# A two-layer image transformer on one core: wider DRAM rows, another order of the softmax steps, a rebuilt last pass and a predicated mask

## The chip, the core and the metric

The kernel runs on one core of a Trainium2 chip. Its time is the device time of one execution in microseconds (us); a profile is one execution recorded by the hardware. The engines are TensorE (PE, matrix products), VectorE (DVE), ScalarE (ACT), GpSimd (POOL) and SyncE (SP), which here only issues the DMA transfers.

## The reference

64 images of 3x64x64 become 1024 tokens of 256 numbers. With `ln` the normalisation of a token:

```
h = patches @ W + b + pos                         # 16 tokens for each image
h = h + attention0(ln(h))                         # 16 heads of 64, causal among the image's 16 tokens
h = h + quantised_ffn(ln(h))                      # relu(x @ w1 + b1), fp8 grid, @ fp8(w2), fp16 grid
h = h + attention1(ln(h))                         # causal, with a distance term (alibi)
h = h + int8(ln(h)) @ int8(rhs) * both scales     # a scale for each token and each column
```

## The kernel before

The tokens lie in 8 tiles of 128. Two halves of 4 tiles go through each layer, which makes four attention **passes**: 0 and 1 are layer 0, 2 and 3 are layer 1. Every fp32 product of the projections is made of three products of a high and a low part (`split_product`): ACT rounds the high part out of PSUM, and DVE or POOL subtracts it for the low one.

Each engine's program is written out by hand in its own function, and semaphores join them. PE writes into two rings of PSUM: four banks emptied by ACT (`uses_of_a` numbers their uses in order) and two slots emptied by DVE (`uses_of_d`). PE waits for a bank until the use four places earlier is emptied.

A pass works on the 16 heads in four **units** q of four heads:

- PE: `project_v`, `project_qk` (L475), then `scores(p, q)` (L515) into a DVE slot; two or three projections later `attend(p, q)` (L533) multiplies probabilities and values. `out_hi` and `out_lo` (L553, L554, L562) add up the output projection: pairs 0 to 3 after the scores of unit 3, then 4 and 5, then 6 and 7. In passes 0 to 2 projections of the next stage stand between them as filling.
- DVE: `softmax_shift(q)` takes the scores out of PSUM (four pieces of 32 rows, L1123: times `keep` in layer 0, plus alibi in layer 1), adds `masked` in layer 0 (L1131), takes the row maximum (L1133) and subtracts it (L1136). `softmax_finish(q)` waits for ACT's exp (L788), sums (L1142), divides (L1147) and transposes into `pt` (four times L1157), for which `attend` waits.
- ACT empties the banks (L784 v, L770 q, L775 k, L801 o, each o twice: in full and as high part), and does exp in its place in that order.
- POOL subtracts for the low parts of o (`split_o`, L385), raises the variance to -0.5 (`power`, L348), adds the output bias.

The order on DVE in a pass is shift(0), normalise, finish(0), shift(1), finish(1), shift(2), finish(2), shift(3), finish(3). DVE also splits `wo0` in pass 0 (L1062), and after the last unit adds the output to h (L1183), takes the statistics of each token (L937, then six small instructions, L945 to L954).

At the start SP issues the transfers of the list `loads` (L315): the patches in pieces of 256 columns, the patch weights, the biases, then six pieces of the weights of layer 0. The embedding's products follow (L624, L635); the transposes of the first half (L456) stand ahead of its last tile. ACT rounds three weight pieces before these transposes and three behind them (L765); DVE subtracts for each (L1013). The second product of `project_qk(0, 0)` waits for the sixth.

The end: behind `attend(3, 2)` PE turns the quantised rhs (L594, L597); DVE quantises the tokens of the first half behind its last softmax unit (`quantise_tokens`, L977 to L995), PE turns them (L468) and multiplies behind all of pass 3 (`int8_product`, L608). The second half is added to h, normalised, quantised (tiles 4 and 5 on POOL, L368 to L374), turned and multiplied; DVE scales the products (L1003), and POOL and DVE add h (L428, L1246) ahead of four stores.

Of the kernel before, what the change touches and what calls it, by code (L numbers as in the profile page):

```python
# [22 lines left out]
ALU = mybir.AluOpType  # L23
ACT = mybir.ActivationFunctionType
# [5 lines left out]
F32R = mybir.dt.float32r  # L30

# [21 lines left out]
INT8_MAX = 127.0  # L53
HI, LO = 0, 1
# [14 lines left out]
def uses_of_a():  # L69
# [6 lines left out]
    for p in range(PASSES):  # L76
# [5 lines left out]
        order += [(p, "v", 5), *qk(p, 6, 7), (p, "v", 6), (p, "o", 2), (p, "o", 3), (p, "v", 7)]  # L82
        if p < PASSES - 1:
            order += [("x", p, i) for i in range(HT)]
        order += [(p, "o", 4), (p, "o", 5)]
        if p == 1:
            order += [("f", 0, 0), ("f", 0, 1)]
        elif p < PASSES - 1:
            order += qk(p + 1, 0)
        else:  # L90
            order += [("rhs", 0), ("rhs", 1), ("scale", 0), ("scale", 1)]
        order += [(p, "o", 6), (p, "o", 7)]
# [6 lines left out]
        elif p < PASSES - 1:  # L99
            order += qk(p + 1, 1)  # L100
        else:
            order += [("int8", 0, i) for i in range(HT)]
    order += [("int8", 1, i) for i in range(HT)]
# [3 lines left out]
def uses_of_d():  # L107
# [7 lines left out]
    order += [("product", half, s) for half in range(HALVES) for s in range(D_OUT)]  # L115
# [6 lines left out]
def build(nc, t):  # L122

    with ExitStack() as ctx:
# [12 lines left out]
        patches = early[:, 0:KF * TOKENS].rearrange("p (k n) -> p k n", k=KF)  # L137
        tok_w = early[:, KF * TOKENS:KF * (TOKENS + D)].rearrange("p (k n) -> p k n", k=KF)
        tok_bias = sb("tok_bias", [P, D])
        pos = sb("pos", [P, D])  # L140
# [47 lines left out]
        scaled = work[:, 6 * HALF:10 * HALF].rearrange("p (i d) -> p i d", i=TILES)  # L188
# [16 lines left out]
        y = ot[:, 0:4, :].rearrange("p k (i d) -> p (k i) d", d=D)  # L205
        pt = sb("pt", [P, 2, UNIT, HP])
        rowmax = sb("rowmax", [P, UNIT])
# [3 lines left out]
        halves = sb("halves", [P, 4, HT])  # L211
        idle = sb("idle", [P, 1])
        mean = sb("mean", [P, TILES])
# [10 lines left out]
        trec = sb("trec", [P, HT])  # L224

# [15 lines left out]
        xq_ready = sem("xq_ready")  # L241
        var_ready = sem("var_ready")
        rstd_ready = sem("rstd_ready")
        xt_lo = sem("xt_lo")
        o_even = sem("o_even")
        o_lo = sem("o_lo")
# [7 lines left out]
        trec_ready = sem("trec_ready")  # L254
        rounding = sem("rounding")
        y_ready = sem("y_ready")
# [3 lines left out]
        consts = sem("consts")  # L260
        ones_ready = sem("ones_ready")
# [12 lines left out]
        def tiles(s):  # L274

            cols = slice(s * 2 * P, (s + 1) * 2 * P)
            return [(f"patches{s}", patches[:, :, cols], t["patches"][:, :, cols])]

        def first_chunks():

            return [load for k in range(KF) for load in (
                (f"tok_w{k}", tok_w[:, k, :], t["tok_w"][:, k, :]),
                (f"patches0_{k}", patches[:, k, 0:2 * P], t["patches"][:, k, 0:2 * P]))]

        def second_chunks():

            return [(f"patches1_{g}", patches[:, 2 * g:2 * g + 2, 2 * P:4 * P],
                     t["patches"][:, 2 * g:2 * g + 2, 2 * P:4 * P]) for g in range(KF // 2)]

        loads = [  # L290
            *first_chunks(), *second_chunks(),
            ("tok_bias", tok_bias[:, :], t["tok_bias"]), ("pos", pos[:, :], t["pos"]), *tiles(2), *tiles(3),
# [16 lines left out]
        def _(sp):  # L309
# [8 lines left out]
            for i in range(TILES // 2):  # L318
                if i < TILES // 2 - 1:
                    sp.wait_ge(y_ready, 2 * i + 2)  # L320
                else:
                    sp.wait_ge(y_last, 2)
                sp.dma_start(out[:, 2 * i:2 * i + 2, :], y[:, 2 * i:2 * i + 2, :]).then_inc(y_out, 16)
            sp.wait_ge(y_out, 16 * (TILES // 2))

        @block.gpsimd
        def _(pool):
# [11 lines left out]
            pool.wait_ge(loaded["tok_bias"], 16)  # L339
            pool.wait_ge(loaded["pos"], 16)  # L340
            pool.tensor_tensor(tok_bias[:, :], tok_bias[:, :], pos[:, :], ALU.add).then_inc(tokb_ready, 1)
# [21 lines left out]
            def quantise_tokens():  # L363

                x = xn[:, 0:2, :]
                pool.wait_ge(trec_ready, 1)
                for i in range(2):
                    pool.tensor_scalar(xn[:, i, :], xn[:, i, :], trec[:, i:i + 1], MAGIC, ALU.mult, ALU.add)\  # L368
                        .then_inc(rounding, 1)
                pool.wait_ge(rounding, 2)  # L370
                pool.tensor_scalar(x, x, MAGIC + INT8_MAX, MAGIC - INT8_MAX, ALU.min, ALU.max).then_inc(rounding, 1)
                power(8, 1, 2, HT)
                pool.wait_ge(rounding, 3)
                pool.tensor_scalar(xq[:, 0:2, :], x, MAGIC, None, ALU.subtract).then_inc(rounding, 1)  # L374

            def attention(p, normalised):
# [18 lines left out]
                add_bias()  # L395
                split_o(0)
                split_o(1)
                split_o(2)
                split_o(3)
                if p < PASSES - 1:  # L400
                    split_all(p)
                split_o(4)
                split_o(5)
                split_o(6)
                split_o(7)

            power(0, 0)
            power(1, 1)
# [902 lines left out]
```

## Time and profile before

| what | us |
|---|---|
| median of 3 runs (lowest, highest) | 315.71 (314.86, 316.18) |
| the profiled execution | 315.15 |
| its span, first to last instruction | 313.4 |
| busy: PE | 288.8 (92%) |
| busy: DVE | 229.0 (73%) |
| busy: ACT | 156.8 (50%) |
| busy: POOL | 90.3 (29%) |
| mean granted clock of TensorE | 0.971 |

The span is what the timeline covers; the execution's own time has 1.75 us more around it. Busy shares are means over stages: PE is at 90% or more in all but a few fortieths of the span, and at 20 to 50% in the last two. An fp32 product of PE leaves two records, one of rounded parts leaves one.

### The profile page before, as it was taken

To read this page: it belongs to the slowest core of one execution; us is meant where nothing else is said; L and a number is where in the kernel's file an instruction comes from. 1 tells how busy PE (TensorE), PEld (TensorE's weight loads), DVE (VectorE), ACT (ScalarE), POOL (GpSimd) and SP (SyncE) were. 2 spreads that over 40 slices of the span, in tenths; PEclk is the share of its full clock that TensorE was granted. 3 is DMA by queue.
4 is the path that set the end of the run, shared out by engine and by line. 5 is a ranking of instruction groups with operands and counts; after the bars stand their busy time and mean duration, and the time that the engine had idled before them with its cause. 6 is when DMAs were issued, how large, how long until landed. Compare 5 with 4: busy or idle time off the path is not lost.

```text
span 313.4 us, 7807 instructions
## 1 busy us (share of the span) xinstructions
PE 288.8 (92%) x3364; PEld 239.6 (76%) x3364; DVE 229.0 (73%) x456; ACT 156.8 (50%) x270; POOL 90.3 (29%) x99
## 2 busy tenths in 40 slices
PE   8999999998999999999998999999999999988522
PEld 7778778888888788979886777788988778777401
DVE  0069699998449978952687998697807669789495
ACT  1037784773724376563868334568462446724300
POOL 3010510324515020633340450034353103303463
PEclk9999999999999999999999999999999999997955
DMA  6999400000000000400930000000000000000003
GB/s 189 291 391 411 150 3 2 2 3 0 4 0 2 2 2 3 135 4 0 311 127 0 1 2 3 0 2 2 2 2 2 2 0 2 2 3 2 0 0 134
DMA packets 9265, 17.19 MB, mean 55 GB/s; under 512 B 1424, under 2 KB 6928, under 8 KB 8720
## 3 DMA queue, kind: packets, MB, share of 16 engines
q1 hardware_dynamic: 9232, 16.71, 15.2%
q8 instruction: 26, 0.43, 0.6%
q14 instruction: 7, 0.06, 0.1%
HBM read 15.66 MB, written 1.05 MB: 53 GB/s over the span
## 4 chain that ended last, share of the span: by engine, by line
PE 58%; DVE 26%; ACT 4%; DMA 3%; issue 3%; SPq 3%; POOL 1%; DVEq 0%; ACTq 0%
PE banks L475 38%; DVE pt L1157 6%; DVE work L1123 5%; PE banks L533 4%; PE dslot L515 4%; PE dslot L553 4%; PE dslot L554 3%; DMA work<-wqkv_dram 3%; PE dslot L562 3%; SPq L315 3%; DVE work L1147 2%; DVE wqkv L1013 2%; DVE rowsum L1142 1%; POOL xt L356 1%; DVE work L1131 1%
## 5 line engine op out<-in xcount | busy, mean ns | idle before, releaser
L475 PE MATMUL banks<-xt,wqkv 128*128 128x512 f32 x384 | 93.2, 396 | 0.7 <-POOL xt L356 0.6
L475 PEld LDWEIGHTS banks<-xt,wqkv 128*128 128x128 f32 x384 | 71.5, 188 | 18.5 <-POOL xt L356 0.9
L475 PE MATMUL banks<-wqkv,xt 128*128 128x512 f32 x192 | 51.5, 404 | 0.0
L1157 DVE STREAM_TRANSPOSE pt<-work 32x512 f32<-32x512 f32 x64 | 45.0, 703 | 1.2
L385 POOL TENSOR_TENSOR ot_lo<-ot_full,ot_hi 128x512 fp32r<-128x512 f32 x16 | 20.3, 1287 | 74.1 <-ACT ot_hi L801 74.1
L475 PEld LDWEIGHTS banks<-wqkv,xt 128*128 128x128 f32 x192 | 34.8, 188 | 8.1
L385 POOL TENSOR_TENSOR ot_lo<-early,ot_hi 128x512 fp32r<-128x512 f32 x16 | 20.2, 1286 | 65.8 <-ACT ot_hi L801 65.8
L554 PE MATMUL dslot<-wo_lo,ot_hi 128*128 128x256 f32 x128 | 31.9, 285 | 0.0
L784 ACT ACTIVATE work<-banks 128x512 f32<-128x512 f32 x24 | 14.2, 597 | 29.0 <-PE banks L475 26.5
L1183 DVE TENSOR_TENSOR h<-dslot,h 128x256 f32<-128x256 f32 x16 | 6.0, 415 | 29.7 <-PE dslot L562 29.7
L348 POOL TENSOR_TENSOR rstd<-veps,mhalf 128x4 f32<-128x4 f32 (+1 forms) x9 | 9.5, 1056 | 53.5 <-DVE veps L954 53.5
L554 PEld LDWEIGHTS dslot<-wo_lo,ot_hi 128*128 128x128 f32 x128 | 24.7, 193 | 0.1
L1123 DVE TENSOR_TENSOR work<-dslot,keep 32x512 f32<-32x512 f32 x32 | 22.0, 687 | 2.7 <-PE dslot L515 1.7
L1142 DVE TENSOR_REDUCE rowsum<-work 128x16 f32<-128x512 f32 x16 | 11.0, 685 | 17.0 <-ACT work L788 17.0
L475 PE MATMUL banks<-xt,w 128*128 128x512 f32 x96 | 23.2, 397 | 0.0
L1123 DVE TENSOR_TENSOR work<-dslot,alibi 32x512 f32<-32x512 f32 x32 | 22.0, 687 | 1.0
L801 ACT ACTIVATE ot_hi<-banks,bqkv 128x512 fp32r<-128x512 f32 x32 | 22.0, 689 | 0.0
L475 PEld LDWEIGHTS banks<-xt,w 128*128 128x128 f32 x96 | 17.7, 187 | 4.2
L356 POOL TENSOR_TENSOR xt<-xt_full,xt 128x256 fp32r<-128x256 f32 x20 | 15.5, 804 | 10.7 <-ACT xt L753 10.7
L770 ACT ACTIVATE work<-banks,bq 128x512 f32<-128x512 f32 x16 | 11.1, 693 | 14.8 <-PE banks L475 14.8
L533 PEld LDWEIGHTS banks<-pt,work 64*64 64x64 f32 x768 | 13.9, 138 | 5.7 <-issue 3.5
L788 ACT ACTIVATE work<-work 128x512 f32<-128x512 f32 x16 | 10.0, 626 | 15.3 <-DVE work L1136 15.3
(118 smaller groups left out, 511.1 us busy)
## 6 DMA issues: line engine op xcount, KB each, us to landing
work<-wqkv_dram SPq DMA_DIRECT2D x6, 512.0 KB, 10.3
early<-wqkv_dram SPq DMA_DIRECT2D x6, 512.0 KB, 5.7
ot<-w_dram SPq DMA_DIRECT2D x2, 1024.0 KB, 13.4
early<-patches_dram SPq DMA_DIRECT2D x2, 768.0 KB, 8.6
wo<-wo_dram SPq DMA_DIRECT2D x1, 1024.0 KB, 13.5
early<-wo_dram SPq DMA_DIRECT2D x1, 1024.0 KB, 9.2
out_dram<-ot SPq DMA_DIRECT2D x4, 256.0 KB, 2.2
early<-tok_w_dram SPq DMA_DIRECT2D x6, 128.0 KB, 2.8
```

What stands on the lines that cost most here:

```text
L356: pool.tensor_tensor(xt[:, LO, :, cols], xt_full[:, :, cols], xt[:, HI, :, cols].bitcast(F32), ALU.subtract).then_inc(xt_lo, 1)
L385: pool.tensor_tensor(ot_lo[layer][:, pair, :], ot_full[layer][:, pair, :], ot_hi[:, pair, :].bitcast(F32), ALU.subtract).then_inc(o_lo, 1)
L475: mm = pe.matmul(out, lhsT(a, k), rhs(b, k), start=((k, a, b) == terms[0]), stop=((k, a, b) == terms[-1]))
L515: mm = pe.matmul(slot[rows, e, at:at + HP], qt[pair % 4][dims, cols], kt[pair % 4][dims, cols], start=True, stop=True)
L533: mm = pe.matmul(out[c][e * DH:(e + 1) * DH, at:at + HP], v[pair // 4 * HT + i][rows, head * DH:(head + 1) * DH], pt[rows, unit % 2, (e * ...
L553: pe.matmul(out, ot_hi[:, k, cols], wo_hi[layer][k], start=(k == 0), stop=False)
L554: pe.matmul(out, ot_hi[:, k, cols], wo_lo[layer][:, k, :], start=False, stop=False)
L784: act.activation(v[n], filled((p, "v", n))[:, :], ACT.Copy).then_inc(act_emptied, 1)
L801: ins = act.activation(dst[:, pair + j, :].rearrange("p (i c k) -> p i c k", c=2, k=HP), src, ACT.Identity, bias=bqkv[layer][:, 2 * PAIRS ...
L1123: ins = dve.tensor_tensor(dst, src, m, ALU.mult if layer == 0 else ALU.add)
L1142: step(dve.tensor_reduce(rowsum[:, :], s, AX.X, ALU.add))
L1157: last = dve.transpose(pt[rows, q % 2, :, near], S[rows, q % 2, :, :])
```

## The change

1. **Rows in DRAM.** Patch weights and the first patches lie side by side in `first` (2 KB for each partition and chunk, four transfers), the other patches tile pair by tile pair (6 KB rows, three transfers), and the two biases together. Nothing is computed differently.
2. **Layer 0's mask.** `kept` is filled twice with `masked` by POOL once; DVE copies the scores over it where `keep` is not zero (`copy_predicated`, L1224). The addition of L1131 goes. The split of `wo0` moves from DVE to POOL.
3. **Order on DVE.** The taking of the scores becomes `take(q)`, and stands ahead of `softmax_finish(q - 1)` for units 2 and 3.
4. **Statistics** of a token by `bn_aggr` (L1058) and one addition.
5. **The last pass.** ACT centres the first half's tokens, DVE works out their factors behind shift(1), POOL quantises them; the turns of the rhs and of these tokens stand ahead of `attend(3, 1)`, their product ahead of `attend(3, 2)`, which itself stands ahead of all `out_hi`. h enters the output sum as a product with the identity. Units 6 and 7 of o get their low part from PSUM by DVE (`split_last`). ACT and POOL scale the products and add h (`empty_product`, `finish`), and the last two tiles are stored one by one.

```diff
+FIRST = [slice(0, 1), slice(1, 2), slice(2, 4), slice(4, 6)]
 # uses_of_a
+        if p == PASSES - 1:
+            order += [("rhs", 0), ("rhs", 1), ("scale", 0), ("scale", 1)]
+            order += [("int8", 0, i) for i in range(HT)]
+        order += [(p, "o", 2), (p, "o", 3), (p, "v", 7)]
...
+            order += [("product", 0, s) for s in range(D_OUT)]
         order += [(p, "o", 4), (p, "o", 5)]
...
+            return [(f"first{c}", first[:, ks, :], t["first"][:, ks, :]) for c, ks in enumerate(FIRST)]
...
+            return [(f"patches{s}", patches[:, s - 1, :, :], t["patches"][:, s - 1, :, :])]
 # gpsimd
+            def quantise_tokens():
+                pool.wait_ge(factor_ready, 1)
+                for i in range(HT):
+                    pool.tensor_scalar(xn[:, i, :], xn[:, i, :], factor[:, i:i + 1], MAGIC, ALU.mult, ALU.add)\
...
                 split_o(0)
                 split_o(1)
+                if p == PASSES - 1:
+                    quantise_tokens()
                 split_o(2)
                 split_o(3)
...
+                    finish(0)
+                    finish(2)
 # tensor
+                    if pairs[0] == 0 and p == PASSES - 1:
+                        pe.wait_ge(h_biased, PASSES)
+                        pe.matmul(out, ident[:, :], h[:, HT + i, :], start=True, stop=False)
...
                 project_v(p, 6)
+                if p == PASSES - 1:
+                    turn_rhs()
+                    turn_quantised()
                 attend(p, 1)
                 scores(p, 3)
                 project_v(p, 7)
                 if p < PASSES - 1:
                     turn(p, normalised)
+                else:
+                    int8_product(0, 0)
+                    int8_product(0, 1)
+                    attend(p, 2)
                 for tiles in ((0, 1), (2, 3)):
                     out_hi(p, range(4), tiles)
                     out_lo(p, range(4), tiles)
-                attend(p, 2)
-                fill()
 # scalar
                 exp(p, 2)
                 empty_v(p, 6)
+                if p == PASSES - 1:
+                    empty_rhs()
+                    empty_int8(0)
                 empty_o(p, 1)
 # vector
-                            m = keep[rows, :].rearrange("p (x k) -> p x k", x=1).broadcast_to([WIN, UNIT, WIN])
+                            m = keep[rows, :].bitcast(U32).rearrange("p (x k) -> p x k", x=1)
+                            ins = dve.copy_predicated(kept[rows, q % 2, :, :], m.broadcast_to([WIN, UNIT, WIN]), src)
...
-                    if layer == 0:
-                        settle()
-                        m = masked[:, :].rearrange("p (u k) -> p u k", u=1).broadcast_to([P, UNIT, WIN])
-                        step(dve.tensor_tensor(s, s, m, ALU.add))
...
+                take(0)
                 softmax_shift(0)
                 if p < PASSES - 1:
                     normalise(norm, 1 - half)
                 softmax_finish(0)
+                take(1)
                 softmax_shift(1)
-                if p == 0:
-                    split_wo0(0)
+                if p == PASSES - 1:
+                    factors(6, 0, 0, HT)
+                take(2)
                 softmax_finish(1)
                 softmax_shift(2)
-                if p == 0:
-                    split_wo0(1)
+                take(3)
                 softmax_finish(2)
                 softmax_shift(3)
                 softmax_finish(3)
                 if p == PASSES - 1:
-                    quantise_tokens(6, 0, 0, HT)
+                    split_last(6)
+                    split_last(7)
...
+                            step(dve.bn_stats(stats[:, 2 * s + e, :], dslot[n % D_RING][:, e, 0:D]))
+                        statistics(half, 2 * s, 2 * s + 2)
+                    return
```

What it does to the order of the instructions shows at three places. **DVE in pass 2, units 1 and 2**, before (L1123 takes scores, L1157 ends a finish; these rows begin with unit 1's taking):

```order
L1123 TENSOR_TENSOR work<-dslot,alibi 32x512 x4
L1133 TENSOR_REDUCE rowmax<-work 128x16
L1136 TENSOR_TENSOR work<-work,rowmax 128x512
L1142 TENSOR_REDUCE rowsum<-work 128x16
L1144 RECIPROCAL rinv<-rowsum 128x16
L1147 TENSOR_TENSOR work<-work,rinv 128x512
L1157 STREAM_TRANSPOSE pt<-work 32x16x32 x4
L1123 TENSOR_TENSOR work<-dslot,alibi 32x512 x4
L1133 TENSOR_REDUCE rowmax<-work 128x16
L1136 TENSOR_TENSOR work<-work,rowmax 128x512
L1142 TENSOR_REDUCE rowsum<-work 128x16
L1144 RECIPROCAL rinv<-rowsum 128x16
```

and now (L1228 takes, L1264 ends a finish):

```order
L1228 TENSOR_TENSOR work<-dslot,alibi 32x512 x4
L1240 TENSOR_REDUCE rowmax<-work 128x16
L1243 TENSOR_TENSOR work<-work,rowmax 128x512
L1228 TENSOR_TENSOR work<-dslot,alibi 32x512 x4
L1249 TENSOR_REDUCE rowsum<-work 128x16
L1251 RECIPROCAL rinv<-rowsum 128x16
L1254 TENSOR_TENSOR work<-work,rinv 128x512
L1264 STREAM_TRANSPOSE pt<-work 32x16x32 x4
L1240 TENSOR_REDUCE rowmax<-work 128x16
L1243 TENSOR_TENSOR work<-work,rowmax 128x512
L1228 TENSOR_TENSOR work<-dslot,alibi 32x512 x4
L1249 TENSOR_REDUCE rowsum<-work 128x16
```

The taking of unit 2's scores stood behind the transposes of unit 1 and now stands ahead of its sum; so does unit 3's ahead of unit 2's.

**PE in the last pass, from the seventh v projection on**, before (L533 is attend, L515 scores):

```order
L475 MATMUL banks<-wqkv,xt 128x512 x6
L533 MATMUL banks<-pt,work 64x64 x32
L515 MATMUL dslot<-early 64x64 x32
L475 MATMUL banks<-wqkv,xt 128x512 x6
L553 MATMUL dslot<-wo_hi,ot_hi 128x256
L554 MATMUL dslot<-wo_lo,ot_hi 128x256
L553 MATMUL dslot<-wo_hi,ot_hi 128x256
```

and now (L570 is attend, L548 scores; L641 and L644 turn the rhs, L501 the tokens, L654 is their product, L593 the product of h and the identity):

```order
L508 MATMUL banks<-wqkv,xt 128x512 x6
L641 MATMUL banks<-identb,rhs 128x128 x4
L644 MATMUL banks<-rhs,ones 128x128 x2
L501 MATMUL banks<-identb,w2q 128x128 x8
L570 MATMUL banks<-pt,work 64x64 x32
L548 MATMUL dslot<-early 64x64 x32
L508 MATMUL banks<-wqkv,xt 128x512 x6
L654 MATMUL banks<-rq,early 128x256 x8
L570 MATMUL banks<-pt,work 64x64 x8
L570 MATMUL banks<-pt,early 64x64 x8
L570 MATMUL banks<-pt,work 64x64 x8
L570 MATMUL banks<-pt,early 64x64 x8
```

Fourteen instructions of the int8 work stand between the seventh v projection and `attend(3, 1)`, and `attend(3, 2)` (four rows of L570), which stood behind the whole accumulation of pairs 0 to 3, now stands ahead of it.

**SP at the start**, before, from the last of six pairs of 128 KB transfers:

```order
L315 DMA early<-tok_w_dram 128x256
L315 DMA early<-patches_dram 128x256
L315 DMA early<-patches_dram 128x2x256 x3
L315 DMA tok_bias<-tok_bias_dram 128x256
L315 DMA pos<-pos_dram 128x256
L315 DMA early<-patches_dram 128x6x256 x2
L315 DMA work<-wqkv_dram 128x1024 x6
```

and now, all of them:

```order
L319 DMA early<-first_dram 128x512 x2
L319 DMA early<-first_dram 128x1024 x2
L319 DMA early<-patches_dram 128x1536
L319 DMA biases<-biases_dram 128x512
L319 DMA early<-patches_dram 128x1536 x2
L319 DMA work<-wqkv_dram 128x1024 x6
```

Nineteen transfers ahead of the weights have become eight.

## Rows read from the trace of the kernel before

**Rows 1.** Waits of PE: engine, line, who released it: us in total, times, longest.

```profile
PE banks L456 <- ACT work L811: 1.1, 1, 1.1
```

**Rows 2.** Timeline, start: start us, length us, engine, instruction, count, [idle before].

```profile
3.70 4.52 PE L624 MATMUL dslot<-early 128*128 128x256 f32 x16
...
5.91 1.93 SPq L315 DMA_DIRECT2D early<-patches_dram  x4
...
20.31 1.06 ACT L765 ACTIVATE wqkv<-work 128x1024 fp32r<-128x1024 f32 x1 [18.31 <-DMA work<-wqkv_dram]
...
24.49 1.04 PE L456 MATMUL banks<-ident,xn 128*128 128x128 f32 x8
...
30.00 2.35 DVE L1013 TENSOR_TENSOR wqkv<-work,wqkv 128x1024 fp32r<-128x1024 f32 x2
```

**Rows 3.** Stretches: busy time by engine, granted clock, DMA share, GB/s.

```profile
4.00:6.00 2.00, 2.00 (x8) 1.63 (x8) 0.00 (x0) 0.00 (x0) 0.00 (x0) 1.00 0.91 249
18.00:20.00 2.00, 2.00 (x11) 1.75 (x10) 1.00 (x7) 0.00 (x0) 0.75 (x1) 1.00 1.04 423
```

**Rows 4.** Timeline of pass 2, units 1 to 3, of PE, DVE and ACT.

```profile
202.71 0.69 DVE L1142 TENSOR_REDUCE rowsum<-work 128x16 f32<-128x512 f32 x1 [2.17 <-ACT work L788]
...
203.75 1.11 PE L515 MATMUL dslot<-work 64*64 64x64 f32 x64
...
207.33 2.84 DVE L1123 TENSOR_TENSOR work<-dslot,alibi 32x512 f32<-32x512 f32 x4
...
212.67 0.62 ACT L788 ACTIVATE work<-work 128x512 f32<-128x512 f32 x1
...
213.38 1.16 PE L533 MATMUL banks<-pt,work 64*64 64x64 f32 x64
...
214.36 1.11 PE L515 MATMUL dslot<-early 64*64 64x64 f32 x64
...
217.94 2.84 DVE L1123 TENSOR_TENSOR work<-dslot,alibi 32x512 f32<-32x512 f32 x4
...
224.66 2.85 DVE L1157 STREAM_TRANSPOSE pt<-work 32x512 f32<-32x512 f32 x4
...
228.03 0.46 PE L533 MATMUL banks<-pt,work 64*64 64x64 f32 x16
```

**Rows 5.** Timeline of PE: scores(3) and attend(3) of pass 0, then of pass 1.

```profile
67.23 1.11 PE L515 MATMUL dslot<-early 64*64 64x64 f32 x64
...
82.11 0.46 PE L533 MATMUL banks<-pt,work 64*64 64x64 f32 x16 [0.21 <-DVE pt L1157]
...
124.21 1.11 PE L515 MATMUL dslot<-early 64*64 64x64 f32 x64
...
138.51 0.46 PE L533 MATMUL banks<-pt,work 64*64 64x64 f32 x16 [0.55 <-DVE pt L1157]
```

**Rows 6.** Timeline of PE in the last pass.

```profile
269.18 1.16 PE L533 MATMUL banks<-pt,work 64*64 64x64 f32 x64
...
276.73 0.36 PE L553 MATMUL dslot<-wo_hi,ot_hi 128*128 128x256 f32 x1 [0.68 <-DVE work L1123]
...
279.74 0.46 PE L533 MATMUL banks<-pt,work 64*64 64x64 f32 x16
...
283.51 0.71 PE L597 MATMUL banks<-rhs,ones 128*128 128x128 f32 x4 [2.27 <-ACT ot_hi L801]
```

**Rows 7.** Stretch behind the idle of 281.2 to 283.5 us, columns as in rows 3.

```profile
285.00:287.00 2.00, 2.00 (x14) 1.78 (x15) 1.95 (x4) 0.00 (x0) 0.00 (x0) 0.50 0.03 8
```

**Rows 8.** Groups of DVE from 293.5 us, the first pair's end: busy us, mean ns, idle before.

```profile
L1003 DVE SCALAR_TENSOR_TENSOR work<-dslot,tscale,rsb 128x256 f32<-128x256 f32 x8 | 3.5, 478 | 0.8 <-PE dslot L608 0.8
L977 DVE TENSOR_SCALAR xn<-h,mean,rstd 128x256 f32<-128x256 f32 x4 | 1.7, 464 | 1.0 <-POOL rstd L348 0.9
...
L1183 DVE TENSOR_TENSOR h<-dslot,h 128x256 f32<-128x256 f32 x4 | 1.5, 414 | 3.5 <-PE dslot L562 3.5
...
L990 DVE TENSOR_SCALAR xn<-xn,trec 128x256 f32<-128x256 f32 x2 | 0.8, 457 | 0.0
```

More of the change, by code:

```diff
@@ L100, in uses_of_a @@
             order += qk(p + 1, 1)
-        else:
-            order += [("int8", 0, i) for i in range(HT)]
-    order += [("int8", 1, i) for i in range(HT)]
+    for s in range(D_OUT):
+        order += [("int8", 1, 2 * s), ("int8", 1, 2 * s + 1), ("product", 1, s)]
     return {key: n for n, key in enumerate(order)}
@@ L422, in _ @@
             power(7, 1, 0, 2)
-            quantise_tokens()
-            for i in range(0, TILES - 2, 2):
-                pool.wait_ge(dve_emptied, D_AT["product", i // HT, i % HT // 2] + 1)
-                for e in range(2):
-                    pool.tensor_tensor(y[:, i + e, :], scaled[:, i + e, :], h[:, i + e, :], ALU.add)\
-                        .then_inc(y_ready, 1)
+            power(8, 1, 2, HT)
+            finish(HT)
         @block.tensor
@@ L523, in attend @@
                 pe.wait_ge(pt_ready, p * UNITS + unit + 1)
-                out = [a_use((p, "o", 2 * unit + c)) for c in range(2)]
+                apart = p == PASSES - 1 and unit == UNITS - 1
+                if not apart:
+                    out = [a_use((p, "o", 2 * unit + c)) for c in range(2)]
                 for j in range(2):
                     pair = 2 * unit + j
+                    if apart:
+                        out = [a_use((p, "o", pair)), a_use((p, "o", pair, "b"))]
                     for i in range(HT):
@@ L634, in embed @@
                     for k in range(KF):
-                        mm = pe.matmul(slot[:, e, 0:D], patches[:, k, i * P:(i + 1) * P], tok_w[:, k, :],
+                        mm = pe.matmul(slot[:, e, 0:D], patch(k, i), first[:, k, 0:D],
                                        start=(k == 0), stop=(k == KF - 1))
@@ L753, in empty_turn, with empty_int8 @@
                     act.activation(xt[:, HI, :, cols], src, ACT.Copy).then_inc(act_emptied, 1)
-            def empty_int8(half):
-                for i in range(HT):
+            def empty_int8(half, first=0, last=HT):
+                for i in range(first, last):
                     src = filled(("int8", half, i))[:, 0:D // 2].bitcast(BF16).rearrange("p (k n) -> p k n", k=KD)
```

388 lines of the change are left out of this document (232 added, 156 removed).

## The prediction

> **What bounds the kernel now.** I read the page first: TensorE (PE) is busy for 92% of the span, as the table above has it. So the question at each edit is not what an engine saves but whether PE stops for it. The waits by engine then show that PE hardly stops between 32 and 273 us (its longest wait there is 1.1 us, at the transposes ahead of layer 1 [rows 1]); the other stalls lie at the start, at `attend(3)` of passes 0 and 1, and in the last 30 us. I read those places in the timeline, in order of time. One more reading governs the whole: a timeline row gives start, length and, in brackets, the idle time and who ended it, so a PE row without brackets means PE did not wait.
>
> **The start.** PE runs the embedding from 3.70 us and reaches the first transposes at 24.49 us [rows 2]. Their 84 records at 0.222 us need 18.8 us; 2 us of the 20.8 are late chunks. SyncE issues one transfer every 0.48 us (four in 1.93 [rows 2]), and the first ones carry 128 KB each. From 4 to 6 us the queues move 249 GB/s at a DMA share of 0.91, with rows of 1 KB; from 18 to 20 us, with weight rows of 4 KB, 423 GB/s at 1.04 [rows 3]. So the engines are occupied by short rows, and rows of 2 to 6 KB should go at 250 to 420 GB/s. Nineteen transfers ahead of the weights become eight. Then 4.7 MB up to the first weight piece at about 400 GB/s from 2 us on land near 14 us instead of 20.3 [rows 2]. That gain of 6 us is mostly covered: PE still has 18.8 us of embedding, ScalarE splits the last three weight pieces only behind the transposes, and VectorE (DVE) ends the last low part at 32.35 [rows 2], for which PE's second `project_qk` matmul group waits. All of these move with the transposes, that is by the 2 us of late chunks less 0.2 for the first, which still has to land. I take **-1.8 us**; the bounds are 0 (rows of 2 KB no faster than those of 1 KB) and -2.2.
>
> **Scores taken before `softmax_finish`.** This edit reads like a gain: DVE idles 2.17 us before `rowsum`, waiting for exp [rows 4], and `take` (2.87 us from 207.33 to the next instruction) could stand there. But the trace of pass 2 says what `take` itself waits for. The scores of unit 2 end on PE at 203.75 + 1.11 = 204.86, whereas exp of unit 1 was free to start `softmax_finish(1)` at 202.71; the scores of unit 3 end at 215.47, and exp of unit 2 had ended by 213.3 [rows 4]. So the new order puts DVE's finish behind a wait for PE, which lies later.
> - Unit 1: its probabilities are ready at 204.86 + 0.1 + 2.87 + 4.6 = 212.45; PE needs them after 36 more records, at 213.38 [rows 4]. No stall. (4.6 us is a finish: 202.71 to 207.33 [rows 4].)
> - Unit 3: after the scores' end DVE runs take, finish(2), shift, then waits for exp, and runs finish(3). Rows give take, shift, exp and finish together: 217.94 to 227.51, 9.57 us. With another finish, 4.6, and 0.15 of latency that is 14.3 us. In pass 2, `attend(3)` starts at 215.5 + 14.3 = 229.8 instead of 228.03: +1.7 us.
> - The same sum in pass 1 starts at 125.3 and gives 139.65 against 138.51; in pass 0 at 68.3 and 82.65 against 82.11 [rows 5]. So +1.15 and +0.55. The layer 0 mask addition (0.7 us per unit) and the two weight splits given to POOL drop off DVE, but ahead of the scores' end, where DVE then waits anyway: nothing. The stall of 0.8 us that `out_hi` had in pass 0 for a free slot goes too, and only lengthens the stall at `attend(3)`.
> The term is **+3.4 us**, with 0 and +4.5 as ends: 0 if PE had slack there, 4.5 if the later exp(2) also holds back ScalarE's evictions by 0.35 us per pass. A predicated copy has no row. The nearest is the multiplication it replaces, 0.7 us for the same PSUM tile and mask; twice that is the other end (it may pass over the data twice). I take 0.7, as the operands and shape are those. Filling `kept` costs POOL two copies of 128x512 in a stretch in which it idles. The splits of wo0 on POOL (about 2.5 us each by twice its 1.28 us for 128x512) are needed 25 us later.
>
> **The last pass up to the last accumulation.** Before, its seventh v projection ends at 269.2, and `attend(1)` and the scores of unit 3 take 2.0 us more [rows 6]. Now come six small transposes and sums of the rhs and eight int8 transposes, each with a bank that ScalarE must empty first. ScalarE is held by exp(2), which cannot start before 269.7 (the scores of unit 2 end 8.6 us, 36 records, ahead of 269.2, at 260.6; plus 0.1 of latency, take 2.87, finish 4.6, shift 1.45). Then v6, four rhs evictions and two of the int8 ones follow (2.8 us), so `attend(1)` starts at 272.5, not 269.2, and the scores of unit 3 end at 274.6 instead of 271.2. Now `attend(2)` stands ahead of `out_hi`, and it needs take and finish behind those scores: 274.6 + 7.6 = 282.2. PE has v7 and two int8 products, 2.4 us, so it **idles some 5.2 us**. Behind it stand 1.1 (`attend(2)`), the two stretches of 24 accumulations (276.73 to 279.74, 3.0 us each [rows 6]), four products of h with the identity (fp32, 1.8), `out_hi(4,5)` 1.9, `attend(3)` 1.1, `out_lo` 0.9, the first half of pairs 6 and 7 1.4, small waits 0.2. That is 14.4: the first output tile pair is done at 296.6 instead of 293.5. Term **+3.1 us** (ends +1.5 and +4.5). DVE has its `split_last` and POOL its `finish(0)` beside this work, in time.
> **The clock.** Before, an idle stretch of 2.27 us at 281.2 was followed by a granted clock of 0.50, the 1.2 GHz level of the two, from 285 to 287 [rows 6, 7], and it had lasted some 3.4 us when the matmuls were fast again. The same lies in the time before, so a second such loss is only charged for the gap of 5.2 us: 3.4 us at half speed cost 1.7, but the one of before (also 1.7) is gone with its gap. My sum above took full speed against a record that holds that loss, so it counts: **+1.5 us**, ends 0 and +3.4.
> The Trainium skill, page "TensorE: Matmul & The Clock Gate", section "Why this matters for your kernels", asks that long idle gaps between bursts of matmuls be avoided because the array falls to its lower level. That speaks against this order. By the page only the long gap would cost; by the row a gap of 2.3 us did already, so the int8 stretch is in danger as well (a rival, below).
>
> **The tail.** From the first output pair, DVE loses: four additions of h 1.5 us, four normalisations 1.7 and their 0.9 of waiting for POOL, the first pair of scaled products 0.9 of the 3.5 [rows 8], and 0.8 by two aggregations for two times six small operations. It gains the rounding of tiles 4 and 5, which POOL did (0.8 + 0.4 + 0.4), and 0.4 of tiny scalings. That is -5.8 + 2.0 = **-3.8 us** (ends -2 and -5). From the last rounding on, the chain (transposes, eviction, product, scaling, addition, store) is the old one.
>
> **The sum.** -1.8 + 3.4 + 3.1 + 1.5 - 3.8 = +2.4 us, against the profiled execution of 315.15 us: 317.5 us. The median of the runs shown is 0.56 higher, 315.71; measured against it my figure is +0.6%. No change from 0.5% (1.6 us) on either side can be told from noise.
>
> **Rivals.**
> 1. *Takes that fit into the wait for exp* (faster). If DVE finds the scores already there, each pass ends earlier: no +3.4, and the stalls of passes 0 and 1, 1.0 and 0.55, go. 317.5 - 3.4 - 1.55 = 312.5 us. It decides if scores(3) end before exp(2). For it: DVE's idle time [rows 4]. Against: the ends of the scores in three passes. Other ways to this side (a start that gains more) share its chance. 0.16.
> 2. *The clock holds or the last pass loses less* (no change): without 1.5, 316.0 us. For it: PE still works 14 us after the gap. Against: the clock after the old gap. 0.22.
> 3. *The lower level spreads*: the int8 stretch, where PE works under half of 3 us, and the three new stalls of 1.3 to 1.7 us bring it as well: 1.2 + up to 3 x 1.7; half of it gives 321 us. Against: PE's wait of 1.1 us [rows 1] brought none. By the page only the long gap counts, and this rival would not come. 0.13.
> 4. *The predicated copy takes twice as long*: +2 us per take. Then unit 1 is late by 1.0 and unit 3 by 2 more, in two passes: 323.5 us. Nothing speaks for it but that no row excludes it. 0.08.
> 5. *The longer rows are no faster*: then the start gives 0, 319.3 us. It lies in the forecast's range. The two bandwidths of [rows 3] speak against it.
>
> **How the numbers follow.** The forecast, slower by 0.6% of the median, has 0.41. The range reaches from rival 1 to rival 3: 312.2 to 321.0, which leaves out rival 4 and the outer half of rivals 1 and 3. Faster by over 0.5%: rival 1 and a little of 2, 0.18. Within 0.5%: most of rival 2 and the low edge of the forecast, 0.27. Slower: 0.55.
>
> **What would show it.** Right: in passes 0 to 2 a PE wait of over 1 us at `attend(3)` released by DVE's transposes; DVE idle before `take(2)` and `take(3)` released by PE; the first weight piece near 14 us and the first projection near 26 us; a PE gap of about 5 us before `attend(2)` of the last pass with a clock of 0.50 behind it; a tail of 16 us instead of 19.9. Wrong: `take` without idle time ahead of it, a copy far from 0.7 us, or no gap in the last pass.

## The result, and the profile after

| | before | changed |
|---|---|---|
| median of 4 runs (lowest, highest), us | 315.66 (314.86, 316.18) | 323.12 (322.15, 325.51) |
| the profiled execution, us | 315.15 | 323.63 |
| its span, us | 313.4 | 321.6 |

The ratio is 1.025, with a 95% interval from 1.019 to 1.031: slower, as forecast, but by 8.2 us of span where I had 2.4. Medians are over the runs in a kernel's faster state: of e9 and of e11 below one slow run each (323.30 and 327.17 us) is left out.

First PE's waits in the changed kernel (waits by engine: releaser, total, times, longest), which answer to [rows 1]:

```profile
PE banks L570 <- DVE pt L1264: 12.5, 4, 5.5
PE banks L501 <- DVE w2q L1107: 5.2, 2, 4.4
PE banks L654 <- ACT early L812: 1.3, 2, 0.6
PE dslot L675 <- DMA early<-first_dram: 1.2, 1, 1.2
```

Four waits of `attend` for the probabilities now take 12.5 us. Before, it had two, of 0.8 us in all:

```profile
PE banks L533 <- DVE pt L1157: 0.8, 2, 0.6
```

The timeline of pass 2, DVE and the two PE rows at its ends, answers to [rows 4]:

```profile
209.28 2.84 DVE L1228 TENSOR_TENSOR work<-dslot,alibi 32x512 f32<-32x512 f32 x4 [4.39 <-PE dslot L548]
...
218.71 1.11 PE L548 MATMUL dslot<-early 64*64 64x64 f32 x64
219.89 2.84 DVE L1228 TENSOR_TENSOR work<-dslot,alibi 32x512 f32<-32x512 f32 x4 [1.71 <-PE dslot L548]
222.76 0.69 DVE L1249 TENSOR_REDUCE rowsum<-work 128x16 f32<-128x512 f32 x1
223.05 3.30 POOL L359 TENSOR_TENSOR xt<-xt_full,xt 128x256 fp32r<-128x256 f32 x4
223.48 0.25 DVE L1251 RECIPROCAL rinv<-rowsum 128x16 f32<-128x16 f32 x1
223.77 1.28 DVE L1254 TENSOR_TENSOR work<-work,rinv 128x512 f32<-128x512 f32 x1
225.08 2.85 DVE L1264 STREAM_TRANSPOSE pt<-work 32x512 f32<-32x512 f32 x4
...
231.09 0.69 DVE L1254 TENSOR_TENSOR work<-work,rinv 128x512 f32<-128x512 f32 x1
231.81 2.85 DVE L1264 STREAM_TRANSPOSE pt<-work 32x512 f32<-32x512 f32 x4
...
234.72 0.46 PE L570 MATMUL banks<-pt,work 64*64 64x64 f32 x16 [2.35 <-DVE pt L1264]
```

Read it from the two brackets on L1228: DVE idles 4.39 and 1.71 us for PE's scores, and for over half of this time the exponentials that it could have finished lie ready (exp(1) ends at 207.0 us, exp(2) at 218.8, the takes begin at 209.28 and 219.89). Behind the second take stands finish(2), then the shift, exp and finish(3), and PE meets the end of that chain at 234.72. One row is longer than its twin: the multiplication by `rinv` takes 1.28 us at 223.77 and 0.69 at 231.09, and only the first runs beside POOL's splits of xt (L359).

The last pass, its int8 product and `attend(2)`, answers to [rows 6]; below it the granted clock of six windows (us, PE busy (records), clock, DMA share, GB/s), against [rows 7]:

```profile
280.03 1.14 PE L548 MATMUL dslot<-early 64*64 64x64 f32 x64
281.24 2.84 DVE L1228 TENSOR_TENSOR work<-dslot,alibi 32x512 f32<-32x512 f32 x4 [4.89 <-PE dslot L548]
282.61 1.05 PE L654 MATMUL banks<-rq,early 128*128 128x256 bf16 x8
289.12 0.71 PE L570 MATMUL banks<-pt,work 64*64 64x64 f32 x16 [5.47 <-DVE pt L1264]
```
```profile
84.50:87.50 3.00, 3.00 (x26) 0.58 0.03 5
144.00:148.00 4.00, 4.00 (x37) 1.00 0.02 4
235.00:239.00 4.00, 4.00 (x88) 1.00 0.02 4
286.00:290.00 4.00, 0.88 (x32) 0.80 0.20 68
290.00:294.00 4.00, 4.00 (x54) 0.50 0.22 70
294.00:298.00 4.00, 4.00 (x27) 0.85 0.00 0
```

Behind the gap of 5.47 us PE works at the lower level, and so it does after the first of the three stalls (84.5 to 87.5 us), but not after the second and third, which end at 142.9 and 234.7 us. The tail, from the statistics of the first output pair, answers to [rows 8]:

```profile
306.54 0.76 DVE L1290 BATCH_NORM_STATS2 stats<-dslot 128x6 f32<-128x256 f32 x2 [0.83 <-PE dslot L609]
307.34 0.25 DVE L1058 BATCH_NORM_AGGREGATE moments<-stats 128x2 f32<-128x6 f32 x2
312.33 0.61 PE L501 MATMUL banks<-identb,w2q 128*128 128x128 bf16 x4 [4.41 <-DVE w2q L1107]
317.69 0.88 DVE L1357 SCALAR_TENSOR_TENSOR early<-banks,tscale,rsb 128x256 f32<-128x256 f32 x2 [2.42 <-PE banks L654]
319.05 0.82 SPq L327 DMA_DIRECT2D out_dram<-early  x2
```

It lasts 15.1 us (306.5 to 321.6), where the old one took 19.9.

**Where the 8.2 us went.** The starts of the first scores of each pass (timeline rows of `scores`) divide the span. Columns are the lengths of the stretches in us; e1 is the first experiment, e6 the sixth.

| stretch | before | changed | e1 | e6 |
|---|---|---|---|---|
| start to pass 0's scores(0) | 38.21 | 37.87 | 38.70 | 36.96 |
| pass 0, to pass 1's | 55.06 | 57.90 | 55.14 | 55.15 |
| pass 1 and FFN, to pass 2's | 90.13 | 91.99 | 89.66 | 89.66 |
| pass 2, to pass 3's | 55.79 | 58.13 | 56.04 | 55.77 |
| pass 3, to its scores(3) | 30.97 | 34.14 | 33.23 | 33.23 |
| from there to the end | 43.24 | 41.57 | 33.53 | 33.53 |
| span | 313.4 | 321.6 | 306.3 | 304.3 |

The first row varies from run to run of the same code. Over all profiles here the start takes 38.06 to 38.41 us with the old transfers (3 profiles), 37.39 to 38.70 with the four first transfers of the changed kernel (9), and 36.96 and 37.02 with six (2). So the difference of 0.34 us between the first two columns cannot be told from nothing.

### The profile page after: what moved, and what is told of

It reads as the page before. It is cut to its first block, busy times and chain, and to the rows that moved or that the text cites. A ratio compares the mean times of both kernels' runs of the same rounds, so it can differ in the third digit from the quotient of the medians.

```text
span 321.6 us, 7822 instructions
## 1 busy us (share of the span) xinstructions
PE 291.8 (91%) x3372; PEld 243.7 (76%) x3372; DVE 218.8 (68%) x426; ACT 160.8 (50%) x286; POOL 105.5 (33%) x111
## 4 chain that ended last, share of the span: by engine, by line
PE 69%; DVE 20%; ACT 4%; issue 3%; DMA 2%; POOL 1%; SPq 0%; DVEq 0%; ACTq 0%
PE banks L508 41%; DVE pt L1264 6%; PE dslot L548 5%; PE banks L570 5%; PE dslot L596 4%; PE dslot L598 3%; PE dslot L609 3%; PE dslot L675 3%; DVE work L1228 3%; PE dslot L685 2%; DVE work L1254 2%; DMA early<-first_dram 2%; DVE kept L1224 2%; DVE rowsum L1249 2%; POOL xt L359 1%
## 5 line engine op out<-in xcount | busy, mean ns | idle before, releaser
L1264 DVE STREAM_TRANSPOSE pt<-work 32x512 f32<-32x512 f32 x64 | 45.0, 703 | 1.2
L405 POOL TENSOR_TENSOR ot_lo<-early,ot_hi 128x512 fp32r<-128x512 f32 x16 | 20.9, 1330 | 62.3 <-ACT ot_hi L854 62.3
L405 POOL TENSOR_TENSOR ot_lo<-ot_full,ot_hi 128x512 fp32r<-128x512 f32 x14 | 18.4, 1336 | 61.0 <-ACT ot_hi L854 61.0
L598 PE MATMUL dslot<-wo_lo,ot_hi 128*128 128x256 f32 x128 | 32.9, 291 | 0.0
L1228 DVE TENSOR_TENSOR work<-dslot,alibi 32x512 f32<-32x512 f32 x32 | 22.0, 687 | 14.2 <-PE dslot L548 13.3
L351 POOL TENSOR_TENSOR rstd<-veps,mhalf 128x4 f32<-128x4 f32 (+1 forms) x9 | 10.3, 1148 | 64.2 <-DVE veps L1063 64.2
L1224 DVE COPY_PREDICATED kept<-keep,dslot 32x512 f32<-32x512 uint32 x32 | 23.7, 742 | 10.2 <-PE dslot L548 9.4
L570 PE MATMUL banks<-pt,work 64*64 64x64 f32 x768 | 17.1, 228 | 12.7 <-DVE pt L1264 12.5
L570 PEld LDWEIGHTS banks<-pt,work 64*64 64x64 f32 x768 | 14.2, 140 | 17.5 <-issue 8.7
L598 PEld LDWEIGHTS dslot<-wo_lo,ot_hi 128*128 128x128 f32 x128 | 25.7, 201 | 0.4
L1300 DVE TENSOR_TENSOR h<-dslot,h 128x256 f32<-128x256 f32 x12 | 4.5, 415 | 27.2 <-PE dslot L609 27.2
L854 ACT ACTIVATE ot_hi<-banks,bqkv 128x512 fp32r<-128x512 f32 x30 | 20.7, 691 | 0.0
L359 POOL TENSOR_TENSOR xt<-xt_full,xt 128x256 fp32r<-128x256 f32 x20 | 16.8, 874 | 11.0 <-ACT xt L806 11.0
```

What stands on the lines that cost most here:

```text
L359: pool.tensor_tensor(xt[:, LO, :, cols], xt_full[:, :, cols], xt[:, HI, :, cols].bitcast(F32), ALU.subtract).then_inc(xt_lo, 1)
L405: pool.tensor_tensor(ot_lo[layer][:, pair, :], ot_full[layer][:, pair, :], ot_hi[:, pair, :].bitcast(F32), ALU.subtract).then_inc(o_lo, 1)
L570: mm = pe.matmul(out[c][e * DH:(e + 1) * DH, at:at + HP], v[pair // 4 * HT + i][rows, head * DH:(head + 1) * DH], pt[rows, unit % 2, (e * ...
L598: pe.matmul(out, ot_hi[:, k, cols], wo_lo[layer][:, k, :], start=False, stop=False)
L854: ins = act.activation(dst[:, pair + j, :].rearrange("p (i c k) -> p i c k", c=2, k=HP), src, ACT.Identity, bias=bqkv[layer][:, 2 * PAIRS ...
L1224: ins = dve.copy_predicated(kept[rows, q % 2, :, :], m.broadcast_to([WIN, UNIT, WIN]), src)
```

## The experiments

My theory after the result: the order on DVE carries the whole loss, the rest of the change is a gain. The rivals: the predicated copies and the splits moved to POOL make DVE late (rival A); or only PE's own order in the last pass costs (rival B).

**e1, the old order on DVE.** In all four passes each take stands behind the finish of the unit before:

```
-                take(2)
                 softmax_finish(1)
+                take(2)
                 softmax_shift(2)
-                take(3)
                 softmax_finish(2)
+                take(3)
                 softmax_shift(3)
```

> The changed kernel with one thing undone: in all four passes DVE does softmax_finish(q-1) ahead of take(q). Theory (DVE's finish stands behind its wait for the scores, and its lateness reaches PE): the three stalls of 2.3 us at attend(3) shrink to at most 1 us, with the clock loss behind the first of them, which takes 7 us off passes 0 to 2; in the last pass finish(2) is done before the scores of unit 3, the gap of 5.5 us shrinks to about 1 us and the clock loss behind it goes with it, another 4 to 6 us. Together 311 to 313 us. Rival A (the predicated copies and POOL's split of wo0 make DVE late, not the order): 321 to 323 us. Rival B (only the last pass's own order on PE, attend(2) ahead of out_hi, costs): the last pass keeps its gap, 316 to 317 us.

Measured: 307.66 us, ratio to before 0.976 (0.973 to 0.979). Lower than even the theory had it: the order costs 15.5 us, and without it the change is 7 us faster than the kernel before. Rivals A and B fall. By the table the 7 us lie behind `scores(3)` of the last pass, 9.7 us shorter than before, against 2.3 us more ahead of them in that pass; the new statistics and the rebuilt last pass were not run apart, so how they share this is not shown. The waits of e1 hold no `attend` for DVE at all:

```profile
PE banks L501 <- DVE w2q L1107: 5.2, 2, 4.4
PE banks L654 <- ACT early L812: 1.3, 2, 0.6
PE dslot L596 <- DVE kept L1224: 1.1, 1, 1.1
PE dslot L675 <- DMA early<-first_dram: 1.1, 1, 1.1
```

In the last pass DVE ends unit 2 at 274.05 us, as the scores of unit 3 end (273.91), so `attend(2)` follows the int8 product at once, and the clock never falls before the tail:

```profile
270.48 0.69 DVE L1254 TENSOR_TENSOR work<-work,rinv 128x512 f32<-128x512 f32 x1
271.20 2.85 DVE L1264 STREAM_TRANSPOSE pt<-work 32x512 f32<-32x512 f32 x4
...
272.77 1.14 PE L548 MATMUL dslot<-early 64*64 64x64 f32 x64
...
275.35 1.05 PE L654 MATMUL banks<-rq,early 128*128 128x256 bf16 x8
...
276.32 0.63 PE L570 MATMUL banks<-pt,work 64*64 64x64 f32 x15
```
```profile
275.00:279.00 4.00, 4.00 (x84) 1.00 0.03 6
279.00:283.00 4.00, 4.00 (x32) 1.00 0.19 66
283.00:287.00 4.00, 4.00 (x34) 1.00 0.21 70
287.00:291.00 4.00, 4.00 (x86) 1.00 0.00 0
```

**e2, the old order in passes 0 to 2 only** (the same edit under `if p < PASSES - 1`).

> As the run before, but the last pass keeps the changed order. Theory: passes 0 to 2 get back 7 us and the last pass stays as it is, 316 us. Rival A: 322 us. The difference to the run before is the order's share in the last pass: 4 to 5 us by the theory, 0 by rival B.

Measured: 316.14 us, ratio 1.004 (1.002 to 1.006). Passes 0 to 2 give back 7.0 us, as the theory has it, and the last pass holds the other 8.5, twice what I expected of it: its stretch behind scores(3) is 40.49 us long against 33.53 in e1. The gap of 5.5 us accounts for most, the clock behind it for some 3.

**e3, the kernel before with the new order alone** (its `softmax_shift` cut into `take` and the rest, and the takes moved).

> The kernel before with only the order on DVE changed: take(2) and take(3) ahead of finish(1) and finish(2), in all passes. Theory: PE waits of 2 to 3 us at attend(3) in passes 0 to 2 (the mask is still two operations, 0.7 us longer in passes 0 and 1), 7 to 8 us together, and 1 to 2 us more at attend(3) of the last pass: 323 to 325 us. Rival A (predicated copies and the moved splits are the cause): 315.5 to 317 us.

Measured: 329.03 us, ratio 1.043 (1.039 to 1.048), above my range by 4 us, and no predicated copy in it. PE waits 2.3 us at `attend(3)` in each of the three passes, and all three stalls are followed by a clock of 0.50. In pass 1, where the stall ends at 144.12 us (columns as in the windows above):

```profile
146.00:148.00 2.00, 2.00 (x12) 0.50 0.00 0
```

The passes are 3.3, 4.0 and 3.8 us longer than before, the stretches from scores(3) to `attend(3)` in them 1.9, 2.4 and 2.3. The rest, 4.6 us in three nearly equal parts, is the lower clock, which my range did not hold.

**e4, the kernel before with the new DRAM rows alone.**

```
-            return [load for k in range(KF) for load in (
-                (f"tok_w{k}", tok_w[:, k, :], t["tok_w"][:, k, :]),
-                (f"patches0_{k}", patches[:, k, 0:2 * P], t["patches"][:, k, 0:2 * P]))]
+            return [(f"first{c}", first[:, ks, :], t["first"][:, ks, :]) for c, ks in enumerate(FIRST)]
```

> The kernel before with only the DRAM rows changed (first, patches, biases). Reading of the changed kernel's trace: weights land 4 us sooner, but PE waits for the second half of the first patches, so the first projection comes 0.3 us sooner: 315.4 us. Rival (as I predicted): 1.8 us sooner, 313.9 us, if the first 0.3 was held down by something else in the changed kernel.

Measured: 314.81 us, ratio 1.000 (0.999 to 1.001). As in the changed kernel, the weights land early (the first piece is rounded at 16.6 us instead of 20.3), and the first scores start 0.3 us sooner, which is within the spread of that row.

**e5, the kernel before with the mask alone** (`kept`, `copy_predicated`, and `wo0` split on POOL).

> The kernel before with only the mask changed: kept filled once, predicated copies in layer 0, both splits of wo0 on POOL. Theory: DVE's chain from the scores of unit 3 to attend(3) gets shorter by the addition (0.69 us) less the dearer copies (4 x 0.055), in passes 0 and 1, where PE waited 0.2 to 0.6 us for it, and out_hi of pass 0 gets its slot sooner: 0.3 to 1.2 us gained, 314.0 us. Rival (the predicated copies cost elsewhere, or POOL's two extra splits of 2.5 us make its split_o late for out_lo): 315 us or more.

Measured: 315.04 us, ratio 0.999 (0.996 to 1.002): no difference that can be told. The predicated copy takes 0.743 us for 0.687 of the multiplication and saves an addition of 0.69 us per unit. PE's waits at `attend(3)` of 0.21 and 0.55 us are gone, as I expected, but `out_hi` in pass 0 waits 1.22 us for its slot where it waited 0.8: pass 0 is 0.2 us longer, pass 1 with the FFN 0.4 shorter.

**e6, e1 with six first transfers.**

```
-FIRST = [slice(0, 1), slice(1, 2), slice(2, 4), slice(4, 6)]
+FIRST = [slice(k, k + 1) for k in range(6)]
```

> The changed kernel with the old order on DVE (the first experiment) and the first patches and weights in six transfers of 256 KB, in place of two of 256 KB and two of 512 KB. Theory (the PE wait of 1.1 us in the embedding is for a 512 KB chunk of which it needs only the first half): the wait falls to 0 to 0.4 us and the time by 0.7 to 1.1 us, 306.8 us. Rival (all bytes ahead land at the same rate, the division changes nothing, or two more issues of 0.48 us push the weights back): 307.6 us or more.

Measured: 306.56 us, ratio 0.972 (0.968 to 0.976), against before 8.7 us less: the best of all kernels here. It is 1.1 us below e1 in the median, as expected, though the two intervals overlap. PE's start in e1 and in e6 (timeline):

```profile
3.84 3.52 PE L675 MATMUL dslot<-early 128*128 128x256 f32 x8
8.47 8.90 PE L675 MATMUL dslot<-early 128*128 128x256 f32 x40 [1.11 <-DMA early<-first_dram]
```
```profile
0.72 2.74 SPq L319 DMA_DIRECT2D early<-first_dram  x6
...
3.74 6.26 PE L675 MATMUL dslot<-early 128*128 128x256 f32 x24
10.19 5.45 PE L675 MATMUL dslot<-early 128*128 128x256 f32 x24 [0.19 <-DMA early<-patches_dram]
```

In e1 PE has eight records of work and then waits for 512 KB that land at once; in e6 it never waits more than 0.2 us, and the first scores start 1.7 us before e1's and 1.25 us before the old kernel's. e1's start is the longest of its kind: the same wait for `first` took 0.4 to 2.0 us in the nine profiles with four first transfers, and in the two with six no wait for a transfer is longer than 0.4.

**e7 and e8, one of the two moves each.** e7 keeps only take(2) ahead of finish(1), e8 only take(3) ahead of finish(2).

```
 e7:  take(2); softmax_finish(1); softmax_shift(2); softmax_finish(2); take(3); softmax_shift(3)
 e8:  softmax_finish(1); take(2); softmax_shift(2); take(3); softmax_finish(2); softmax_shift(3)
```

> The changed kernel with only take(2) ahead of finish(1); take(3) stands behind finish(2) again. By my sum for unit 1 PE does not wait there, and the chain behind it (take 2.9, finish(1) 4.6, shift 1.45, exp, finish(2), take(3)) reaches attend(3) 0 to 1 us late: 308 to 310 us. Rival (each of the two moves costs half): 315 us.

> The changed kernel with only take(3) ahead of finish(2). Theory: this one move makes finish(2) wait for PE's scores of unit 3 and carries nearly the whole loss, three stalls of 2 us or more and the gap of 5 us in the last pass: 320 to 323 us. Rival (half each): 315 us.

Measured: 312.35 us (ratio 0.990, 0.985 to 0.995) and 319.70 us (1.015, 1.010 to 1.021). Over e1 that is 4.7 and 12.0 us; both moves together cost 15.5. (The kernel before took 314.75 us beside e1 and 315.21 beside these two, so such differences carry some 0.5 us.) The move of take(3) carries most, as the theory has it; take(2) costs more than I expected. No `attend` waits in e7; since take(3) now comes later, the slot of its scores is freed later, and `out_hi` waits for it in passes 0 and 1 (first two rows) and 2:

```profile
75.55 0.36 PE L596 MATMUL dslot<-wo_hi_a,ot_hi 128*128 128x256 f32 x1 [1.23 <-DVE kept L1224]
...
133.07 0.36 PE L596 MATMUL dslot<-wo_hi_a,ot_hi 128*128 128x256 f32 x1 [1.22 <-DVE kept L1224]
```
```profile
223.90 0.39 PE L596 MATMUL dslot<-wo_hi,ot_hi 128*128 128x256 f32 x1 [1.22 <-DVE work L1228]
```

e1 has the first of these waits too (1.15 us), but not the other two. In e7's trace passes 0 to 2 are 0.3, 1.5 and 1.2 us longer than in e1, and the last pass up to scores(3) 0.9. In e8's, passes 0 to 2 are 0.9, 1.9 and 1.9 us longer, and the stretch behind scores(3) of the last pass 7.3, by the gap of 5.46 us and the clock of 0.50 behind it. e8's three stalls of 2.2 to 2.3 us in passes 0 to 2 are followed by a clock of 1.00 each time.

**e9 and e10, `attend(2)` of the last pass behind the output products**, on the changed kernel and on e6.

```
                     int8_product(0, 1)
-                    attend(p, 2)
                 for tiles in ((0, 1), (2, 3)):
                     out_hi(p, range(4), tiles)
                     out_lo(p, range(4), tiles)
+                if p == PASSES - 1:
+                    attend(p, 2)
```

> The changed kernel, new order on DVE, with only PE's order in the last pass changed: attend(2) stands behind the output products of pairs 0 to 3 again. Theory: these products (about 7 us with those of h) fill the gap of 5.5 us, which goes with the clock loss behind it; but attend(3) has its own chain behind the scores (16 us from their start), so PE then waits 2 to 3 us there: 3 to 5 us gained on the changed kernel, 318 to 320 us. Rival (DVE's late finish costs the same wherever PE meets it): within 1 us of 323.

> The best kernel so far (old order on DVE, six first transfers, 306.6 us), with attend(2) of the last pass behind the output products of pairs 0 to 3. Theory (with the old order PE waits only 0.2 us at attend(2), so there is nothing to fill, while exp(3) and ScalarE's evictions stay where they are): 306.0 to 307.0 us. Rival (attend(2) early keeps the evictions of o(4, 5) off the end; late, out_hi(4, 5) waits for them): 307.5 to 308.5 us.

Measured: 318.46 us (ratio 1.010, 1.006 to 1.013), 4.7 less than the changed kernel; and 310.55 us (0.985, 0.982 to 0.988), 4.0 more than e6. So the early `attend(2)` is right with the old order on DVE and wrong with the new one. In e10 the rival to my expectation held, and the cost is 2 us above its range: the products of pairs 4 and 5 now wait for the evictions of those pairs.

```profile
PE dslot L596 <- ACT ot_hi L855: 2.6, 1, 2.6
```

The profiled execution of e10 took 308.66 us, the lowest of its six, and shows 2.5 of the 4.0 us; where the rest lies is open.

**e11, e1 with a later DVE**: four more reductions ahead of finish(3) in passes 0 to 2, whose results are not used.

```
+                    if q == 3 and p < PASSES - 1:
+                        for _ in range(4):
+                            settle()
+                            step(dve.tensor_reduce(rowmax[:, :], s, AX.X, ALU.max))
```

> The old order (the first experiment, 307.7 us), with four more reductions of 0.69 us ahead of finish(3) in passes 0 to 2, which compute nothing that is used. DVE's chain there had 0.5, 0.5 and 0.8 us to spare, so PE should wait 2.2, 2.2 and 1.9 us at attend(3). Theory (only DVE's lateness at attend(3) matters, whatever makes it late): 6.3 us more and 0 to 3 x 1.7 us for the clock: 314 to 319 us, nearest 315, and the three passes as long as in the changed kernel within 0.5 us each. Rival (the new order loses time in another way too): these passes stay over 1 us shorter than in the changed kernel although the waits are as long.

Measured: 318.25 us (ratio 1.012, 1.008 to 1.016). The stalls are 3.25 us, not 2: the reductions push the multiplication by `rinv` against POOL's split of o, and it takes 1.72 us. The passes are 4.9, 3.3 and 4.6 us longer than in e1, that is the stall, and in passes 0 and 2, where the clock fell, 1.6 and 1.3 us more. They are 2.1, 1.0 and 2.5 us longer than in the changed kernel, not equal to it within 0.5: the stalls are 0.9 longer, and the clock fell in pass 2 as well. The rival (shorter passes for the same waits) does not hold: in these passes lateness at `attend(3)` is enough for the loss, whatever makes DVE late.

**e12, POOL's splits of xt held back** until unit 2 is in `pt` (changed kernel).

```
                 if p < PASSES - 1:
+                    pool.wait_ge(pt_ready, p * UNITS + 3)
                     split_all(p)
```

> The changed kernel with one wait added on POOL: the splits of xt in passes 0 to 2 begin only when unit 2 is in pt, so that none runs beside DVE's finish(2). Theory (the multiplication by rinv takes 1.27 us in place of 0.69 because POOL's split runs beside it): it takes 0.69 us in all passes, and the wait at attend(3) falls from 2.3 to 1.7 us; the fill projection, which needs the splits (3.2 us), then waits for POOL before it, about 2 us, which eats the gain: 322 to 325 us in all. Rival (the 1.27 us have another cause): it stays 1.27 us in at least two of the three passes.

Measured: 320.39 us (ratio 1.018, 1.015 to 1.022), 2.7 us faster than the changed kernel though PE got a new wait, and below my range. Rows of pass 0:

```profile
72.50 0.69 DVE L1255 TENSOR_TENSOR work<-work,rinv 128x512 f32<-128x512 f32 x1
73.23 2.85 DVE L1265 STREAM_TRANSPOSE pt<-work 32x512 f32<-32x512 f32 x4
...
76.16 3.32 POOL L359 TENSOR_TENSOR xt<-xt_full,xt 128x256 fp32r<-128x256 f32 x4 [4.35 <-DVE pt L1265]
```
```profile
79.54 3.06 PE L509 MATMUL banks<-xt,wqkv 128*128 128x512 f32 x12 [1.41 <-POOL xt L359]
82.98 0.46 PE L571 MATMUL banks<-pt,work 64*64 64x64 f32 x16 [0.38 <-DVE pt L1265]
```

The multiplication of unit 2 is back at 0.69 us in all three passes: POOL's neighbouring split was the cause. PE's two waits, 1.4 and 0.4 us, are shorter than the one of 2.3, and no lower clock followed in pass 0: that pass is 1.9 us shorter than in the changed kernel, the other two 0.5 each.

## Why the prediction was wrong, step by step

- **The direction and the mechanism of the stalls** were right: DVE idle ahead of both takes, released by PE; a stall at `attend(3)` in each of passes 0 to 2; a gap before `attend(2)` of the last pass (5.47 us, forecast 5.2) with the lower clock behind it; a shorter tail.
- **The start**, -1.8: measured -0.34 in the changed kernel, inside its bounds and within the spread of the start. The step that failed is "PE loses 2 us by late chunks, and they go". The first weight piece did land early, at 16.5 us for my 14 and the old 20.3, but chunks 2 to 5 of `first` came as two transfers of 512 KB, and PE waited for them instead. With six transfers the start gives -1.25. The first projection came at 27.43 us, not near 26.
- **Scores taken before finish**, +3.4: measured 7.04 (2.84 + 1.86 + 2.34), the largest miss and the step that failed most: the chain from scores(3) to `attend(3)` was sized too short, and the clock behind its stalls was put at nothing. At `attend(3)`, measured from the start of scores(3), the delays are +1.33, +1.92 and +2.34 us, 5.6 in all. Of the 2.2 us missing, 1.7 is the multiplication by `rinv`, which I took over at 0.69 us in "another finish, 4.6": in its new place it runs beside POOL and takes 0.6 more, three times. 0.4 is the predicated copy, 0.2 more for each take (3.05 against 2.85). The other 1.4 is the clock behind the stall of pass 0, which I had left to rival 3.
- **Unit 1, "no stall"**: true of `attend`, and not the whole. By e7 the move of take(2) alone costs 4.7 us, of which its trace shows 3.0 in passes 0 to 2, where `out_hi` waits for the slot, and 0.9 in the last pass. In the changed kernel the larger delay of unit 3 covers most of the first part.
- **The last pass to its first output pair**, +3.1 and +1.5 for the clock: measured +6.3. The scores of unit 3 came 3.2 us later in the pass (forecast 3.4), and the chain was 0.4 longer than my 7.6 (the multiplication by `rinv` takes 1.02 us there, beside POOL's work). The miss is the clock: windows of 0.80, 0.50 and 0.85 from 286 to 298 us lose some 3 us, not 1.5.
- **The tail**, -3.8: measured -4.8.
- Sum: -0.3 + 7.0 + 6.3 - 4.8 = 8.2 us.

Rival 3 was the nearest in mechanism, for a part: the lower clock followed one of the three new stalls, and lasted longer behind the gap; the int8 stretch did not bring it (granted clock 1.00 from 270 to 286 us). Rival 4's figure, 323.5 us, is nearest to the 323.12 measured, by chance: its copy of twice the length did not come (0.74 us, not 1.4). Rival 2 fails with the clock of 0.50 behind the gap. Rival 1 (takes that fit into the wait) is refuted by the brackets of 4.39 and 1.71 us. Rival 5 (longer rows no faster) is not what held the start back either: the first weight piece lands 3.8 us sooner, and little of that reaches PE.

## What to carry to other kernels

An engine that executes in order should not wait for a producer ahead of work whose input is ready: the question of a reordering is not where the engine idles but what each side waits for, and which wait then stands in front. When an instruction is moved, look at what its neighbours on the other vector engine do at its new place; its old duration holds only there. And a slower bundle can hold a faster kernel: here the move of two lines hid a gain of 7 us, and splitting the bundle found it.

## What the runs showed of the hardware

- **DVE against POOL.** A multiplication of two SBUF tiles of 128x512 takes 0.69 us alone, and 1.27 beside POOL's 128x256 subtractions. In e11 it starts 0.12 us behind a POOL subtraction of 128x512 (1.29 us in the mean of the kernel before) and takes 1.72 us, about the rest of that instruction and 0.69 (1.86 together). Transposes beside the same POOL instructions, with one SBUF input, keep their 2.85 us. The Trainium skill, page "SBUF — State Buffer", section "SBUF: two separate sides", says that a DVE instruction with two SBUF inputs and a POOL one that reads SBUF contend for a port pair, which the first to start holds for its whole duration; with that rule, the trace agrees within 0.14 us.
- **The clock.** Stalls of 2.2 to 2.35 us were followed by the lower level in pass 0 of the changed kernel and in all three passes of e3, and not in the changed kernel's other two passes nor in the three of e8: four of nine. Two of e11's three stalls of 3.25 us were. Each time it cost 1.3 to 1.6 us. What decides between equal stalls stays open. The Trainium skill, page "TensorE: Matmul & The Clock Gate", section "Why this matters for your kernels", asks for no long idle gaps between bursts; the stretch without gaps in e1 held 1.00, which agrees, though shorter gaps than the one of 5.5 us brought the lower level as well.
- **Transfers.** 512 KB that PE needs in halves cost it 0.4 to 2.0 us of waiting in nine profiles (1.1 in e1); with the same bytes as 256 KB each its longest wait for a transfer was 0.2 and 0.4 us in two.
